# Decoder kernel on one core: inverted row sums spread by transpositions, the loop over turns written out

**Profile.** The page is one execution under the profiler, slowest core; times in us unless marked ns, Lnnn a source line. Parts: engine busy times, 40 slices in busy tenths (PEclk is TensorE's granted clock), DMA queues, the critical chain, the costliest instruction groups (busy, mean ns, idle before and its releaser), DMA issues.

```text
span 1041.5 us, 24217 instructions
## 1 busy us (share of the span) xinstructions
PE 901.1 (87%) x10183; PEld 621.8 (60%) x10215; DVE 615.6 (59%) x1335; ACT 393.1 (38%) x726; POOL 77.8 (7%) x167
## 2 busy tenths in 40 slices
PE   3879888999998986789878797889999989668995
PEld 2654635777777476258556455367777766443864
DVE  3796944566564356743667878356656553747245
ACT  2642224655651213033345322265555411310531
POOL 2021100000000010000111102000000000000011
PEclk9995999999999998579889779999999999985989
DMA  8000000000000000000010000000000000000000
GB/s 220 3 4 2 1 1 1 2 1 2 1 2 2 1 1 1 1 2 4 1 50 4 2 2 0 1 2 1 2 2 1 2 1 1 1 1 1 4 2 21
DMA packets 14565, 9.06 MB, mean 9 GB/s; under 512 B 5817, under 2 KB 13782, under 8 KB 14454
## 3 DMA queue, kind: packets, MB, share of 16 engines
q1 hardware_dynamic: 14006, 7.40, 2.7%
q10 hardware_dynamic: 256, 0.05, 0.0%
q0 software_dynamic: 192, 0.01, 0.0%
HBM read 6.41 MB, written 1.05 MB: 7 GB/s over the span
## 4 chain that ended last, share of the span: by engine, by line
PE 71%; DVE 17%; ACT 5%; issue 4%; DMA 1%; POOL 1%; SPq 0%; DVEq 0%; ACTq 0%; POOLq 0%
PE PS L520 58%; PE PS L734 10%; DVE mx L1606 2%; PE PS L606 2%; ACT arena_q L1231 1%; DVE bn L1365 1%; DVE mx L1422 1%; DVE arena_w L1427 1%; DVE x_tm L1375 1%; DVE arena_q L1438 1%; ACT arena_w L1142 1%; DVE arena_q L1443 1%; POOL rstd L453 1%; DMA arena_w<-in_table_sel 1%; ACT arena_q L1080 1%
## 5 line engine op out<-in xcount | busy, mean ns | idle before, releaser
L520 PE MATMUL PS<-arena_q 128*32 128x64 f32 (+7 forms) x3136 | 238.0, 367 | 21.1 <-ACT arena_q L1080 5.1
L520 PEld LDWEIGHTS PS<-arena_q 128*32 128x32 f32 (+3 forms) x3136 | 132.3, 153 | 82.1 <-issue 30.7
L520 PE MATMUL PS<-arena_w,arena_q 128*64 128x128 f32 (+3 forms) x3200 | 157.4, 266 | 7.2 <-issue 2.9
L1080 ACT ACTIVATE arena_w<-PS 128x512 f32<-128x512 f32 x180 | 107.9, 600 | 146.5 <-PE PS L734 127.3
L520 PEld LDWEIGHTS PS<-arena_w,arena_q 128*64 128x64 f32 (+3 forms) x3200 | 119.7, 125 | 44.0 <-issue 40.4
L1492 DVE TENSOR_REDUCE mx<-PS 128x2 f32<-128x1332 f32 x64 | 98.9, 1546 | 70.4 <-PE PS L520 70.4
L734 PE MATMUL PS<-table,arena_w 128*128 128x128 f32 (+1 forms) x768 | 112.9, 283 | 5.8 <-ACT arena_w L1080 5.8
L1179 ACT ACTIVATE arena_w<-PS,nb 128x666 f32<-128x666 f32 x128 | 104.1, 814 | 5.7 <-DVE nb L1494 3.9
L734 PEld LDWEIGHTS PS<-table,arena_w 128*128 128x128 f32 (+1 forms) x768 | 82.0, 143 | 29.6 <-issue 16.1
L1080 ACT ACTIVATE arena_q<-PS 128x512 f32<-128x512 f32 (+6 forms) x60 | 40.8, 709 | 146.9 <-PE PS L520 139.5
L451 POOL TENSOR_TENSOR veps<-mv,epsilon 128x4 f32<-128x4 f32 x36 | 7.2, 201 | 799.7 <-DVE mv L1369 778.4
(11 more groups left out here) (248 smaller groups left out, 1241.6 us busy)
## 6 DMA issues: line engine op xcount, KB each, us to landing
x_tm<-in_x SPq DMA_DIRECT2D x4, 256.0 KB, 5.6
c_w<-in_L_ffn_weights SPq DMA_DIRECT2D x2, 512.0 KB, 6.9
out_x<-result SPq DMA_DIRECT2D x4, 256.0 KB, 2.7
table<-in_table SPq DMA_DIRECT2D x1, 834.0 KB, 4.8
arena_w<-in_table SPq DMA_DIRECT2D x1, 576.0 KB, 7.2
b_wkv<-in_L_xattn_Wkv SPq DMA_DIRECT2D x1, 512.0 KB, 6.9
c_tm<-in_ctx SPq DMA_DIRECT2D x4, 77.0 KB
arena_w<-in_L_ffn_W_fc SPq DMA_DIRECT2D x1, 256.0 KB, 5.4
```

The source lines that it names most:

```text
L520: return pe.matmul(out_, lhsT, rhs, start=start, stop=stop, skip_group_check=True)
L1080: return act.activation(dst, src, ACT.Copy)
```

**Old kernel.**

| what | value |
|---|---|
| time, median of 3 runs | 1049.85 us (1042.83 to 1051.51) |
| time of the profiled execution | 1043.33 us |
| its span | 1041.5 us |
| TensorE busy (PE) | 901.1 us, 87% |
| TensorE weight loads (PEld) | 621.8 us, 60% |
| VectorE busy (DVE) | 615.6 us, 59% |
| ScalarE busy (ACT) | 393.1 us, 38% |
| chain that ended last | PE 71%, DVE 17%, ACT 5%, issue 4% |
| granted TensorE clock, mean | 0.915 of full speed |

**Computes.**

```python
# latent attention of L0_attn
lsc = einsum('bhsd,bhnd->bhsn', GQ, GK) / sqrt(LAT_HD)     # (B, 8, 512, 64), masked causally by chunk
lp  = softmax(lsc, axis=-1)
rem = einsum('bhsn,bhnd->bhsd', lp, GV)
...
# L0_xattn as called: _L0_xattn_ref(ctx_1024, x, ...)
k, v = concatenate([k_x, k_l], 2), concatenate([v_x, v_l], 2)   # 154 + 512 = 666 tokens
sim  = einsum('bhid,bhjd->bhij', q, k)                     # (B, 8, 512, 666)
attn = softmax(sim, axis=-1)
out  = einsum('bhij,bhjd->bhid', attn, v)
out  = transpose(out, (0, 2, 1, 3)).reshape(b, m, INNER)
return out @ Wo
```

**Patch.** The two places where TensorE multiplies the spread inverses with the identity call `transpose` on them, with the same operands and the same destination. The loop over the turns (two; on the queue that issues the loads and stores one, with the last turn's stores after it) is a Python loop on every engine, so that each turn's instructions stand in the program by themselves and every semaphore target and tensor offset is a constant.

```diff
             def stream_in(turn, s):
-                b = bass.ds(STREAMS * turn + s, 1)
+                b = slice(STREAMS * turn + s, STREAMS * turn + s + 1)
...
             def stream_out(turn, s):
                 sp.wait_ge(normed[s].sem, normed[s].at(turn, 9))
-                b = bass.ds(STREAMS * turn + s, 1)
+                b = slice(STREAMS * turn + s, STREAMS * turn + s + 1)
...
-            with sp.Fori(0, TURNS - 1) as turn:
+            for turn in range(TURNS - 1):
...
-            with pool.Fori(0, TURNS) as turn:
+            for turn in range(TURNS):
...
-            with pe.Fori(0, TURNS) as turn:
+            for turn in range(TURNS):
...
-                    m = mm(bank(s, 3)[0:64, cols], lspread[s][:, t, :], ident)
+                    m = pe.transpose(bank(s, 3)[0:64, cols], lspread[s][:, t, :], ident)
...
-                        m = mm(bank(s, 3)[:, t * P:(t + 1) * P], xspread[s][:, t, :], ident)
+                        m = pe.transpose(bank(s, 3)[:, t * P:(t + 1) * P], xspread[s][:, t, :], ident)
...
-            with act.Fori(0, TURNS) as turn:
+            for turn in range(TURNS):
...
-            with dve.Fori(0, TURNS) as turn:
+            for turn in range(TURNS):
```

**After the run.** Change in run time: -1.2%.

The changed kernel takes 1036.03 us (median of 18 runs, 1028.49 to 1044.71); the kernel before took 1048.47 us beside it (18 runs, 1040.76 to 1060.2). The ratio is 0.9875, with a 95% interval of 0.9852 to 0.9898: about 12 to 13 us, or 1.25%, less.

The account below looks back on a forecast made before the run. TensorE was taken to bound the cross-attention of both turns. Spreads 9, latent spreads 1 and written-out turns 4 us made 14 us less, from 1048 to 1034 us, with a range of 1020 to 1044 us.

Parts of the forecast that it names:

- the main cause: Cross-attention of both turns: 16 spreads of four products become four transpositions, 0.6 us less each, 9 us counted.
- every instruction taken out shortens the kernel by its own length: Cross-attention, bounded by TensorE: each instruction removed from its queue saves its own time, about 0.14 us.
- The latent spreads: Latent attention: 16 smaller products lose one instruction each, about 0.14 us; 2 us, counted as 1 us.
- The written-out turns: Loops over the turns: register arithmetic behind each wait and the jump go, worth 4 us.
- half of the 0.14 to 0.15 us of issue ahead of each score product was register arithmetic: TensorE's change from transpositions to scores, 48 places, 7 us in all: about half is arithmetic; other waits give as much.
- The feared cost: Program twice as long: engines wait for instructions, adding 25 us, kernel 1063 us; chance of slower by over 1% 0.05.

**Why the prediction was right.**

Forecast were 1034 us in a range of 1020 to 1044, faster by over 1%; measured were 1036.03 us and a ratio of 0.9875 (0.9852 to 0.9898).

The direction and the main cause were right. The total was right by luck: the code itself is worth about 6 us and not 14, and a gain that nobody forecast filled the gap.

**The main cause: four transpositions instead of four two-instruction products, at 16 places in a stretch that TensorE bounds.** The prediction gave this 9 us, 0.6 us at each place. The cause proved right: with only these spreads changed the kernel took 1036.3 us beside 1048.4 us, and at the same mean clock 7.9 us (± 1.3) less. With each spread transposed twice over, the kernel was back at 1043.37 us beside 1047.42 us, like the kernel whose loops alone are written out (1044.43 beside 1048.4 us). The term was too large, for two reasons. A spread fell from 1.09 to 0.59 us of TensorE's queue, 0.50 us and not 0.6. And the step that every instruction taken out shortens the kernel by its own length failed at 4 of the 16 places, the last spread of each stream and turn: the next work starts 1.03 to 1.05 us after they begin in both kernels, and after the change TensorE waits there 0.4 us for VectorE. In the traces the cross-attention from its first spread to the output projection went from 112.65 to 109.63 us in each turn, 6.0 us in all. What makes up the rest of the 7.9 us isn't shown.

The Trainium skill, "TensorE: Matmul & The Clock Gate", Part 4: PE-mode transpose, puts one transposition in a kernel at about 275 ns and says that such work doesn't count towards TensorE's activity as products do. The first agrees with the 273 ns recorded for the median transposition in the spreads; as it overlaps its neighbours, four of them held the queue for 0.59 us. Of the second no loss showed here: the stretch with the spreads had a granted clock of 1.00 before and after the change.

**The latent spreads.** The prediction gave them 1 us: one instruction fewer at 16 places. The instruction did go, but it saved only 0.02 us each time on the mean, and the 8 value products behind it took 0.09 us longer to the next instruction, 1.04 instead of 0.95 us: 1.0 us more in all. With the products put back in this place alone the kernel was 1.3 us (± 1.1) faster at the same clock. This term had the wrong sign.

**The written-out turns.** The prediction gave them 4 us, on the ground that half of the 0.14 to 0.15 us of issue ahead of each score product was register arithmetic. That step failed: the issue is 0.15 us after the change too, and rounds of the window attention repeat after 4.10 us in both kernels. Nor did the cross-attention's units change, 4.61 us in both. What the loops did cost was the jump, at most 1.84 us of idle TensorE once in the kernel, hidden in the wait for the next input, and about 0.2 us at the loop's entry (from the setup's last group of transpositions to the turn's first it is 2.59 us before and 2.41 us after). Writing out all loops alone gave a ratio of 0.9959 (0.9923 to 0.9996), which looks like the forecast 4 us, but only 0.9 us (± 0.8) of it remain at the same clock. So what looked like this term's size came mostly from another cause.

**What the sum left out: the clock.** At the same mean clock the whole change is worth 6.1 us (± 0.8). That is 6.0 for the spreads and 0.9 for the loops less 1.0 for the latent spreads, and near the 6.6 us between the two profiled spans. The other half of the 12.4 us came with a mean granted clock of 0.918 instead of 0.910, at 8.4 us for 0.01. Whether the change raises the clock stays open. For it speaks that the kernel before had a mean of 0.910 in both its sets of runs beside the experiments, 23 and 17, and every kernel with any part of the change 0.914 or more; the difference from 0.910 to 0.918 is far outside the scatter of the means. Against it speaks that a kernel's own runs range over 0.007 to 0.017 of clock, and that no run tells what in the change would do it. The total was right because this gain, not forecast, stood in for the overestimates.

**The feared cost,** the engines waiting for instructions of a program twice as long, at an assumed half microsecond in some 50 places, did not appear: the units of the cross-attention kept their 4.61 us, and the instruction queue moved 1.31 MB against 1.38 MB before.

**What to carry to other kernels.**

A product with the identity, used to turn a float32 tile, cost two instructions where a transposition cost one; where TensorE was the last to be ready that was worth its full length, and what an instruction holds of the queue can be read from start to start in the trace before anything is built. Check every place and not one of them: at 4 of 16 places VectorE was ready no sooner than before, and nothing was gained. Look at the instructions behind a replaced one as well: here the same exchange with narrower tiles slowed its followers by more than it saved. Read the clock at a place before giving a longer stretch there a cause: the same 32 products took 5.44 us where the clock fell to half inside them, in a kernel with a loop and in one without, and 3.81 us elsewhere. And put the granted clock beside each time: half of this gain came with a higher one, and medians alone don't tell that half from the instructions saved.

**What the runs showed of the hardware.**

- A kernel's time follows its mean granted clock closely: 8.4 us for 0.01 over 107 runs, within 1.2 us. The kernel before ranged over 0.901 to 0.918 of clock and 1040 to 1056 us in two sets of runs.
- 32 products took 5.44 us where the granted clock fell to 0.50 inside them, and 3.81 us at 1.00.
- A jump back in a hardware loop left TensorE idle for 1.84 us behind products at full clock and for 0.21 us behind products at the lower one; neither delayed the next input.
- Waits on a register's value were as quick as waits on a constant: 0.14 to 0.15 us of issue ahead of the same products in both kernels.
- Eight value products took 1.02 us behind a transposition of a 128x64 tile (the second started 0.160 us after the first, and the next transposition 0.203 us after the last) and at best 0.87 us behind and ahead of the product of the same size (0.109 us each); behind 128x128 spreads the 12 value products took 0.80 us either way.
